# A macaron block (experts, attention, experts): two shared groups behind the second layer's blocks, three tiles' statistics first, the value bias through Wo, x by tiles

## The edit

In the second layer the groups 1 and 3 come ahead of the blocks and 2 and 0 behind. So `yo` moves from the third part of `xT` to the memory of the shared part, the result slots behind the second layer go from eight to six, all four transpositions of group 3 stand behind the first gate matmuls, the counting of the routing (`prefix`) stands inside the shared part of group 3, and the four first gathers stand in a row in front of the blocks. Output tiles are stored from the queue that loads the results. Ahead of the attention, the statistics of the first three tiles are handled before those of the fourth, and its first rows have four slots instead of two. The bias of the values is multiplied by `Wo` once and added to `bo`, instead of being added in each group by a matmul. The first four tiles of `x` are loaded one by one.

```diff
-        yo = ex2[:, :].rearrange("p (s n) -> p s n", s=RING)
+        yo = shared[:, :].rearrange("p (s n) -> p s n", s=RING)
...
-        XN_AT = [j % 7 if j < NT else j % 2 for j in range(GT * (len(LN_ORDER) - 1))] + [0, 1, 6, 7]
+        XN_AT = [j % 7 for j in range(NT)] + [0, 1, 6, 7] + [j % 2 for j in range(NT + GT, GT * (len(LN_ORDER) - 1))] + [0, 1, 6, 7]
...
-        BEFORE = [G, G - 1]
+        BEFORE = [G, G - 2]
...
-        YIN_AT = [0, 1, 2, 3, 6, 7, 4, 5] + [0, 1, 6, 7] * 2 + [2, 6, 7, 8, 9, 10, 11, 12] * 2
+        LAST = [2, 6, 7, 10, 11, 12]
+        YIN_AT = [0, 1, 2, 3, 6, 7, 4, 5] + [0, 1, 6, 7] * 2 + [LAST[n % len(LAST)] for n in range(NT)]
...
-            sp.dma_start(x[:, 0:GT, :], xv[:, 0:GT, :]).then_inc(x_s[0], 16)
+            for i in range(GT):
+                sp.dma_start(x[:, i, :], xv[:, i, :]).then_inc(x0_s[i], 16)
...
-            for l in range(2):
-                for t in range(NT):
-                    load_results(l, t)
+            for t in range(NT):
+                load_results(0, t)
+            for m in range(len(LAST)):
+                load_results(1, m)
+            for m, t in enumerate(TILES[1]):
+                sp.wait_ge(comb_s, NT + m + 1)
+                sp.dma_start(out[t * P:(t + 1) * P, :], x[:, t, :]).then_inc(out_s, 16)
+                if m + len(LAST) < NT:
+                    load_results(1, m + len(LAST))
...
-                early = u == l * G + BEFORE[l] - 1
+                early = u == G - 1
...
-            pool.wait_ge(bo_in_s, 16)
-            rsqrt(STAT_ORDER.index(("a", 0)))
+            n = STAT_ORDER.index(("a", 0))
+            pool.wait_ge(var3_s, 1)
+            pool.tensor_tensor(rstd[:, n, 0:GT - 1], veps[:, n, 0:GT - 1], mhalf[:, 0:GT - 1], ALU.pow).then_inc(rstd3_s, 1)
+            pool.wait_ge(var_s, n + 1)
+            pool.tensor_tensor(rstd[:, n, GT - 1:], veps[:, n, GT - 1:], mhalf[:, GT - 1:], ALU.pow).then_inc(rstd_s, 1)
+            pool.wait_ge(bva_s, 1)
...
             for g in TURN[1][:BEFORE[1]]:
                 shared_part(1, g)
+            rows_ready(1)
+            for b in range(RING):
+                gather(1, b)
             experts(1)
...
-            last_rows = [[("f1", 3, 0)], [("f1", 3, 1), ("f1", 3, 2)], [("f1", 3, 3)], []]
+            last_rows = [[("f1", 3, i) for i in range(GT)], [], [], []]
...
+                        if m == 0 and u == l * G + BEFORE[l]:
+                            for s in range(RING):
+                                act.wait_ge(put_s[s], ring_base(l + 1, s))
...
+                    if l and m == 1 and u == G:
+                        router_exp(l)
...
-                        if u == 2 * G - 1 and i == 0:
-                            pe.wait_ge(yo_s, 2 * NB)
+                        if u == l * G + BEFORE[l] and i == 0:
+                            pe.wait_ge(yo_s, (l + 1) * NB)
...
-                                        start=(c == 0), stop=False)
-                    ins = pe.matmul(bank[5][:, i * P:(i + 1) * P], sel_bv[:, :], b12[:, 0:HD], start=False, stop=True)
+                                        start=(c == 0), stop=(c == KC - 1))
...
+            pe.wait_ge(attw_s, 32)
+            pe.matmul(bank[2][:, :], keep[:, C_BQKV + 2:C_BQKV + 3].to_broadcast([P, P]), wo, start=True, stop=True).then_inc(bv_s, 1)
...
-            shared_part(1, 3, between=prefix)
-            shared_part(1, 2, within=table)
+            shared_part(1, 3, within=prefix)
+            table(1)
             experts(1)
+            shared_part(1, 2)
             shared_part(1, 0)
...
-                if n == NT + GT * BEFORE[1]:
-                    ve.wait_ge(zadd_s, 2 * NT)
+                if m >= GT * BEFORE[l]:
+                    ve.wait_ge(zadd_s, n + 1)
...
-            for i in range(GT):
-                combine(0, i)
-                tile_stats("a", 0, i)
-            group_stats("a", 0)
+            ve.wait_ge(bo_in_s, 16)
+            ve.wait_ge(bv_s, 1)
+            ve.tensor_tensor(bo[:, :], bank[2][:, :], bo[:, :], ALU.add).then_inc(bva_s, 1)
+            first = STAT_ORDER.index(("a", 0))
+            for tiles, ready in ((range(GT - 1), var3_s), (range(GT - 1, GT), var_s)):
+                for i in tiles:
+                    combine(0, i)
+                    tile_stats("a", 0, i)
+                ve.wait_ge(bn_s, first * GT + tiles[-1] + 1)
+                for i in tiles:
+                    ins = ve.bn_aggr(mv[:, first, i, :], st6[:, 1, i, :])
+                settle(ins)
+                ve.tensor_scalar(veps[:, first, tiles[0]:tiles[-1] + 1], mv[:, first, tiles[0]:tiles[-1] + 1, 1], EPS, None, ALU.add).then_inc(ready, 1)
```

More of the change, by code:

```diff
@@ L82, in macaron_kernel @@
         sel_sb3 = sb("sel_sb3", [P, P], BF16)
-        sel_bv = sb("sel_bv", [P, P], BF16)
         eoh = sb("eoh", [P, NBP], BF16)
@@ L142, in macaron_kernel @@
         ex1 = xT[:, 1, :, :].rearrange("p c n -> p (c n)")
-        ex2 = xT[:, 2, :, :].rearrange("p c n -> p (c n)")
         xg = work[:, 2048:4096].rearrange("p (s n) -> p s n", s=RING)
@@ L162, in macaron_kernel @@
         keep_in_s, once_s, rw_s, x_s = sem("keep_loaded"), sem("once_loaded"), sem("rw_loaded"), [sem(f"x_loaded{g}") for g in range(G)]
+        x0_s = [sem(f"x_tile_loaded{i}") for i in range(GT)]
         sw12_s, sw3_s, w12_s, w3_s = sem("sw12_loaded"), sem("sw3_loaded"), [sem(f"w12_loaded{n}") for n in range(8)], sem("w3_loaded")
@@ L165, in macaron_kernel @@
         bo_s = sem("attn_bias_added")
+        var3_s, rstd3_s = sem("variance_of_three_ready"), sem("rstd_of_three_ready")
+        bv_s, bva_s = sem("value_bias_projected"), sem("value_bias_added")
         consts_s = sem("consts_ready")
@@ L341, in _ @@
             sp.dma_start(wo, wo_in).then_inc(attw_s, 16)
-            for l in range(2):
-                for t in range(NT):
-                    load_results(l, t)
+            for t in range(NT):
[7 more added lines that the diff above has]
+                    load_results(1, m + len(LAST))
+            sp.wait_ge(out_s, 16 * NT)
         @block.gpsimd
@@ L471, in copy_T, with shared_part @@
                 nc.scalar.activation(dst, bank[k % 2][:, :].rearrange("p (c n) -> p c n", c=KC), ACT.Copy).then_inc(trc_s, 1)
-            last_rows = [[("f1", 3, 0)], [("f1", 3, 1), ("f1", 3, 2)], [("f1", 3, 3)], []]
-            def shared_part(l, g, beside_gate_up=(), beside_down=(), beside=None, between=None):
+            last_rows = [[("f1", 3, i) for i in range(GT)], [], [], []]
+            def shared_part(l, g, beside_gate_up=(), beside_down=(), beside=None):
                 u = SH(l, g)
@@ L507, in shared_part @@
                 high_part(1)
-                if between:
-                    between(l)
                 spread(2 * SF - 1)
@@ L615, in _ @@
                 attention(g)
-            shared_part(1, 1, beside=last_rows, between=router_exp)
-            for g in TURN[1][1:BEFORE[1]]:
-                shared_part(1, g)
+            shared_part(1, 1, beside=last_rows)
+            shared_part(1, 3)
             experts(1)
@@ L621, in _ @@
                 shared_part(1, g)
[L623 to L626, removed]
         @block.tensor
@@ L927, in _ @@
             experts(0)
+            pe.wait_ge(attw_s, 32)
+            pe.matmul(bank[2][:, :], keep[:, C_BQKV + 2:C_BQKV + 3].to_broadcast([P, P]), wo, start=True, stop=True).then_inc(bv_s, 1)
             for i in range(GT):
                 fill("a", 0, i)
-            pe.wait_ge(attw_s, 32)
             for g in range(G):
@@ L986, in tile_stats @@
                 if kind == "f0":
-                    ve.wait_ge(x_s[g], 16)
+                    ve.wait_ge(x_s[g] if g else x0_s[i], 16)
                 elif kind == "a":
@@ L1010, in normalize @@
                 j = LN_AT[kind, g, i]
-                if i == 0:
+                if (kind, g) == ("a", 0) and i < GT - 1:
+                    ve.wait_ge(rstd3_s, 1)
+                else:
                     ve.wait_ge(rstd_s, n + 1)
@@ L1306, in _ @@
             ve.tensor_copy(tri[:, :], once(S_TRI, P))
-            ve.tensor_copy(sel_bv[:, :], once(S_SELV, P))
             ve.memset(ones[:, :], 1.0)
```

## What the kernel has to compute

```python
def attn(x):                                   # 4 sequences of 512 rows
    q, k, v = split(x @ Wqkv + bqkv)           # 3 x 128 columns
    return (softmax(q @ k.T / sqrt(128)) @ v) @ Wo + bo

def ffn(xt):
    scores = softmax(xt @ router_w + router_b) + router_bias
    # keep the 2 best of 4 groups of experts, then the 2 best experts of those
    # gate = their scores, zero elsewhere
    y = sum(gate[:, e] * ((silu(xt @ w1[e] + b1[e]) * (xt @ w2[e] + b2[e])) @ w3[e] + b3[e]) for e in range(16))
    z = (silu(xt @ sw1 + sb1) * (xt @ sw2 + sb2)) @ sw3 + sb3      # shared part, inner width 256
    return y + z

x = x + 0.5 * ffn(layernorm(x))
x = x + attn(layernorm(x))
x = x + 0.5 * ffn(layernorm(x))
```

## Baseline

| | before |
|---|---|
| median of 3 runs | 670.16 us |
| the profiled execution's own time | 667.51 us |
| span of its profile | 665.6 us |
| TensorE (PE) busy | 553.4 us, 83% |
| VectorE (DVE) busy | 479.8 us, 72% |
| GpSimd (POOL) busy | 322.7 us, 48% |
| ScalarE (ACT) busy | 229.7 us, 35% |
| chain that ended last | PE 58%, DVE 26%, issue 6%, ACT 3%, DMA 3%, POOL 3% |
| mean granted clock of TensorE | 0.943 of full speed |

### One profiled run, no edit

How to read it: one execution, slowest core, us unless ns; L and a number is a source line. 1 busy time by engine, 2 the same in 40 slices (tenths; PEclk the granted TensorE clock), 3 DMA queues, 4 the chain that set the end, 5 groups by cost and what they waited for, 6 DMA issues and landing times.

```text
span 665.6 us, 11142 instructions
## 1 busy us (share of the span) xinstructions
PE 553.4 (83%) x3716; PEld 368.1 (55%) x3716; DVE 479.8 (72%) x1013; ACT 229.7 (35%) x457; POOL 322.7 (48%) x296
## 2 busy tenths in 40 slices
PE   1586787849999999809779999989979999999970
PEld 1243333327777777505538576544457777777520
DVE  3889899767777777659887653739927777777498
ACT  1335665253333233103515252443332333332120
POOL 0364354566777776402240303035487777776360
PEclk9988997969999999958998999999989999999985
DMA  9875700144454521083300000110036355420099
GB/s 326 308 288 203 299 1 1 46 113 154 147 170 145 179 97 33 2 315 96 95 32 33 33 33 4 61 65 0 1 94 192 135 176 158 153 96 17 17 389 352
DMA packets 35554, 84.15 MB, mean 126 GB/s; under 512 B 8618, under 2 KB 8746, under 8 KB 34352
## 3 DMA queue, kind: packets, MB, share of 16 engines
q0 software_dynamic: 15040, 33.60, 15.9%
q1 hardware_dynamic: 13408, 37.13, 15.4%
q10 hardware_dynamic: 7056, 12.74, 5.0%
HBM read 61.92 MB, written 37.22 MB: 149 GB/s over the span
## 4 chain that ended last, share of the span: by engine, by line
PE 58%; DVE 26%; issue 6%; ACT 3%; DMA 3%; POOL 3%; ACTq 0%; DVEq 0%; POOLq 0%; SPq 0%
PE bank L641 13%; PE bank L875 6%; PE bank L876 6%; PE bank L879 6%; PE bank L856 6%; DVE x L966 4%; DVE w L983 4%; DVE x L964 4%; PE bank L894 3%; DVE st L992 3%; PE bank L775 2%; PE bank L817 2%; PE bank L809 2%; PE bank L782 2%; PE bank L650 2%
## 5 line engine op out<-in xcount | busy, mean ns | idle before, releaser
L382 POOL DMA_INDIRECT y_d<-xT,sidx x94 | 95.1, 1012 | 59.2 <-DVE xT L1238 54.5
L376 POOL DMA_INDIRECT work<-xn_d,gidx x94 | 97.6, 1038 | 32.1 <-issue 26.3
L875 PE MATMUL bank<-w,xT 128*128 x376 | 88.8, 276 | 0.0
L876 PE MATMUL bank<-w,xT 128*128 x376 | 88.7, 276 | 0.0
L569 ACT ACTIVATE xT<-bank 128x128 f32<-128x128 f32 x94 | 26.1, 278 | 169.8 <-PE bank L879 169.8
L351 POOL TENSOR_TENSOR rstd<-veps,mhalf 128x4 f32<-128x4 f32 x12 | 13.4, 1120 | 145.7 <-DVE veps L1001 145.7
L641 PE MATMUL bank<-xT,sw 128*128 128x512 f16 x336 | 79.0, 393 | 4.4 <-ACT shared L494 2.2
L1217 DVE TENSOR_TENSOR xT<-xT,bank 128x128 f32<-128x128 f32 x94 | 27.1, 288 | 76.1 <-ACT xT L569 76.1
L641 PE MATMUL bank<-w,work 128*128 x282 | 76.2, 379 | 0.0
L1229 DVE TENSOR_TENSOR xT<-bank,xT 128x512 f16<-128x512 f32 x94 | 63.9, 681 | 10.4 <-ACT xT L575 10.4
L1238 DVE COPY xT<-bank 128x512 f32<-128x512 f32 x94 | 64.0, 681 | 0.9 <-PE bank L641 0.9
(11 more groups left out here) (183 smaller groups left out, 1106.8 us busy)
## 6 DMA issues: line engine op xcount, KB each, us to landing
xT<-y_d SPq DMA_DIRECT2D x16, 512.0 KB, 6.6
w<-w_in SPq DMA_DIRECT2D x7, 1024.0 KB, 6.8
xn_d<-xn ACTq DMA_DIRECT2D x20, 256.0 KB, 2.0
work<-y_d SPq DMA_DIRECT2D x10, 512.0 KB, 7.1
x<-x_in SPq DMA_DIRECT2D x4, 1024.0 KB, 12.7
out<-x ACTq DMA_DIRECT2D x16, 256.0 KB, 5.4
w<-w_in SPq DMA_DIRECT2D x1, 3584.0 KB, 11.7
xn_d<-work ACTq DMA_DIRECT2D x12, 256.0 KB, 2.3
```

What stands on the lines that cost most here:

```text
L376: pool.indirect_dma_start(xg[:, s, :], None, xn_d[l][:, :], bass.IndirectOffsetOnAxis(ap=gidx[:, b:b + 1], axis=0), bounds_check=last_toke ...
L382: pool.indirect_dma_start(y_d[l][:, :], bass.IndirectOffsetOnAxis(ap=sidx[:, b:b + 1], axis=0), yo[:, s, :], None, bounds_check=last_resul ...
L875: pe.matmul(o, xgT[:, r, c, 0, :], weights(c, 0), start=False, stop=False)
L876: pe.matmul(o, xgT[:, r, c, 0, :], weights(c, 1), start=False, stop=False)
```

## Expected

VectorE's routing chain, then first-gather issue, bound the time ahead of the blocks; TensorE and GpSimd set the end. 7.5 + 1.5 + 1.2 + 1 + 0.5 - 8.2 = 3.5 us faster: 666.6 us, range 661.5 to 672.0 us.

## Measured

The edit cost 0.89% of the run time.

| | before | after |
|---|---|---|
| median | 669.40 us (4 runs, one more than before the change was timed) | 675.51 us (4 runs, 674.12 to 676.47) |
| ratio | | 1.0089, 95% interval 1.0060 to 1.0117 |
| profiled execution, its span | 667.51 us, 665.6 us | 675.29 us, 673.2 us |
| GpSimd busy | 322.7 us | 325.9 us |
| mean granted clock of TensorE | 0.943 | 0.933 |

What follows compares the result with a forecast made beforehand.

Steps and rivals of the forecast that it cites:

- the small parts: Mostly around attention: three tiles' statistics first with four slots 1.5 us, value bias matmuls dropped 1.2, first x by tiles 1.
- the other two shared parts still fit in the shadow of the routing chain: Ahead of the second layer's blocks: with one of three shared parts gone, the remaining two stay hidden behind VectorE's routing; no size given.
- the earlier softmax: In the second layer's routing: taking the router's softmax earlier may give 0.5 us.
- All four gathers follow the index, first matmul about 7.5 us earlier: Ahead of the second layer's blocks: gathers issue directly after the row index, without GpSimd's work between; first block's matmul 7.5 us earlier.
- 47.6 us behind the blocks: Second layer's tail: TensorE 41 us, last addition 2.6, last combine 1.5, store 2.5; 47.6 instead of 39.4 us.
- combines have slack: Behind the blocks: TensorE and GpSimd set the end, so the combines, starting earlier, have slack; no size given.
- the predicted 7.5 against 8.2 us: Second layer: 7.5 us gained up to the first block's matmul, against 8.2 us coming back behind the blocks.
- The named danger: Behind the blocks: GpSimd and vector work running against each other stretch each part by 5 us more, ending slower, about 676 us.

## Looking back

### Why the prediction was wrong

The prediction was 3.5 us faster, 666.6 us; the kernel measured 675.51 against 669.40 us, 6.1 us slower. The two profiled executions differ by 7.6 us, so they miss the forecast by 11.1 us: 6.5 us in the routing stage, 3.6 us behind the blocks and 1.9 us at the first gathers, less 0.7 us by which the small parts did better and 0.2 us in the blocks.

**What failed: "the other two shared parts still fit in the shadow of the routing chain", and with it 0.5 us from the earlier softmax.** The stage from the last group's inverse deviation to the row index grew from 49.96 to 56.01 us, though one shared part had left it. This new order is the main cause of the slowdown: with it put back and all else of the change kept, the stage took 50.12 us and the kernel 667.91 us, 7.6 us less. Its costliest step is the router's exponential, which the change moved ahead of the second Silu of group 1's shared part. ScalarE takes its work in program order, so it stood at the exponential from 437.66 to 444.56 us, and the Silu came at 445.87 instead of 439.56 us. TensorE, held back by it, reached the matmuls that count the rows of each expert 4.90 us after the choice of the experts was ready; before, it was there in time. With the exponential alone put back the kernel took 670.66 us, 4.85 us less, and that lateness was gone. The rest lies mainly in the four transpositions of group 3, put together ahead of the other gate matmuls of group 1: the first routing step came 17.3 us after the inverse deviation instead of 13.6 us. In one execution with this order (of the kernel with the last shared part shortened, the same code up to there) TensorE's granted clock stayed at 1.00 and the step came after 15.1 us, so about 1.5 us is the order and 2.2 us went with the lower clock (0.82 over the 36 gate matmuls behind the transpositions). The effect of the counting's new place by itself stays open. The prediction gave the claim of the shadow without a sum, and 0.5 us to the earlier softmax; it did not follow the order in which ScalarE and TensorE would reach their work.

**"All four gathers follow the index, first matmul about 7.5 us earlier": right in mechanism, too large in size.** From the index to the first block's matmul the time fell from 12.77 to 7.13 us, 5.6 us. The first gather's earlier issue gave 5.3 us of it. From that issue to the matmul it still took 6.85 us, against 7.18 us, so taking GpSimd's additions out from between the gathers gave 0.3 us, where the forecast left 1.9 us for it. The matmul itself came only 4.0 us earlier, because the index was 1.6 us late.

**"47.6 us behind the blocks": mis-sized.** It was 51.25 us. TensorE's 41 us was right (41.45 us), and the last addition came 2.8 us behind it, where 2.6 us were forecast; but the combine of the last tile ended 3.4 us after that addition, where 1.5 us were forecast, and the end came 3.55 us later, where 2.5 us were. Each tile's combine has two steps, and three of the last eight steps took 1.64 to 1.75 us beside GpSimd's additions; the four behind the last addition took 0.74 to 0.75 us each. So the last four tiles queued up. The Trainium skill, SBUF — State Buffer, section "Who interferes with whom", says that a VectorE instruction with two SBUF inputs contends with a GpSimd instruction that reads SBUF; the combine has two such inputs, and the trace agrees: 1.64 to 1.75 us beside the additions, 0.74 to 0.75 us behind them. Why the end came 1 us later after the last combine is open: with the last part's gate matmuls cut to a third it came 2.5 us after, from the same queue. The "combines have slack" of the prediction holds ahead of the last group only (4.11 us idle before it). With the last part's gate matmuls cut to a third, TensorE ended 6.8 us earlier and the last combine 3.1 us earlier: the two limits, TensorE's chain and VectorE's combines, lie close together.

**The second group behind the blocks was not worth it in any case.** With the routing order put back, the kernel with two groups behind the blocks took 667.91 us; with only the small parts of the change, so with one group there, it took 663.32 us. By the traces 5.6 us were gained ahead of the blocks and 11.6 us lost behind them. Even with the predicted 7.5 against 8.2 us it was a small loss; the forecast of a gain rested on the small parts.

**The small parts: right, and somewhat better than said.** 3.7 us were forecast: 1.5 for three tiles' statistics and four slots, 1.2 for the value bias, 1 for `x` by tiles. Alone they took the kernel from 669.25 to 663.32 us, 5.9 us by the medians and 4.2 us by the traces. In the kernel after, `x` by tiles brings the very first normalization to 8.79 us instead of 11.12 us, and 0.75 us of these 2.3 us is left when the first layer's blocks start (145.07 against 145.82 us); the first attention rows start 1.9 us earlier in all, and the attention up to the last inverse deviation is 2.5 us shorter (128.3 against 130.8 us).

**The named danger** (parts stretched by 5 us each, 676 us) gave the right time by luck: the two parts on TensorE took 20.7 us each, as the one before, and GpSimd and VectorE running against each other cost about 2 us at the last combines (an estimate, 3.4 against 1.5 us behind the last addition), not 10 us.

### What to carry to other kernels

Moving work out of a stage shortens it only if the stage's chain still finds every engine free when it gets there: follow each in-order engine's queue, not the sum of its busy times. A wait moved to the front of a queue (here ScalarE's for the logits) delays all that stands behind it, and that may be what the chain needs next; if work is moved behind a stage, the last link of the new tail must be priced with its neighbours running. A change made of many parts should be timed in its parts: here the ones that gained 5.9 us were hidden under two that cost 7.6 and 4.6 us.

### What the runs showed of the hardware that was not expected

TensorE's granted clock in the routing stage was 1.00 before and 0.87 after, with less work there. Two stretches of the kernel after show it. From the inverse deviation on, TensorE was busy for 4.56 of 7.44 us with the four transpositions and three tiles' router matmuls, between waits; from 430 to 435 us the clock was 0.50, the lower of its two levels (1.2 and 2.4 GHz), and the 36 gate matmuls that follow took 9.65 us against 7.93 us for the next 36. Then TensorE waited 4.92 us, and the down matmuls of group 1 ran at one in 0.43 us, at a clock of 0.50, until 452.6 us, and from there at one in 0.22 us. From the first of them to the next gate matmuls it took 9.06 us, against 7.66 us with the exponential alone put back, where that wait is gone.

The second loss came in both executions of this order (0.60 from 445 to 450 us in the one with the last part shortened). The first came in the kernel after and with the exponential back, but not with the last part shortened, where the clock stayed at 1.00. With the order put back the clock was 1.00 up to 460 us; the stage's mean of 0.92 comes from its end, where TensorE had little left to do (6.0 of 15.1 us busy). So in these runs a wait that an order creates was paid for a second time in the matmuls right behind it.
